# A two-layer graph attention block on eight cores: every engine's calls and all loads in a new order

## The edit

The calls in the five engines' lists and the loads on SyncE stand in another order. No call is added, removed or changed. The start of each list and the end are shown; the middle is reordered in the same way.

```diff
 # SyncE
+            load_xt(0)
             load_w(0)
-            load_xt(0)
+            load_w(1)
             sp.dma_start(W_last_t_sb, W_last_t).then_inc(s_wt, 16)
-            load_w(1)
             load_w(2)
+            load_w(3)
+            load_xt(2)
             load_xt(1)
-            load_w(3)
...
 # ScalarE, start and end
+            xt_high()
             w_high(0)
-            xt_high()
             w_high(1)
+            xw_copy(0)
             score_weights_copy()
             w_high(2)
-            xw_copy(0)
+            scores_low(0)
...
+            pt2_copy(4)
             ot_copy(3)
-            pt2_copy(4)
+            o_exps(4)
             relu(3)
-            o_exps(4)
             ot_copy(4)
 # VectorE, start
             split_a()
+            xt_low()
             score_weights_v(0)
-            mask()
-            xt_low()
             score_weights_v(1)
             score_weights_v(2)
+            mask()
             f_copy(0)
...
 # VectorE, end
-            norm_2(0)
...
+            stats_2(1)
+            norm_2(0)
             spread_g2(4)
             sums_2(3)
-            stats_2(1)
             scores_2(4)
             o_finish(3)
             sums_2(4)
             add_out(2)
             stats_1(2)
+            o_finish(4)
+            norm_2(1)
             gamma_1(2)
-            o_finish(4)
             residual_1(2)
             stats_2(2)
             stats_1(3)
-            norm_2(1)
+            stats_1(4)
             gamma_1(3)
-            stats_1(4)
+            gamma_1(4)
             residual_1(3)
-            gamma_1(4)
+            residual_1(4)
             stats_2(3)
-            residual_1(4)
 # TensorE, start
             warm_scores(1)
+            warm_scores(1)
+            warm_early(1)
             warm_early(1)
             warm_early(1)
             warm_scores(1)
             a_spread()
             warm_scores(1)
             warm_early(1)
+            first_product(0)
             score_weights_last()
-            warm_early(1)
-            warm_scores(1)
-            first_product(0)
             first_product(1)
             score_terms(0)
...
 # TensorE, end
+            att2_transpose(4)
             out_transpose(3)
-            att2_transpose(4)
+            attend_2(4)
             ffn_in(3)
-            attend_2(4)
+            out_transpose(4)
             ffn_add(3)
+            ffn_in(4)
             ffn_out(3)
-            out_transpose(4)
-            ffn_in(4)
             ffn_add(4)
             ffn_out(4)
```

More of the change, by code:

```diff
@@ L238, in load_x @@
                 sp.dma_start(x_sb[:, c * G:(c + 1) * G], x_nodes[c - 1]).then_inc(s_x[c], 16)
+            load_xt(0)
             load_w(0)
-            load_xt(0)
+            load_w(1)
             sp.dma_start(W_last_t_sb, W_last_t).then_inc(s_wt, 16)
-            load_w(1)
             load_w(2)
+            load_w(3)
+            load_xt(2)
             load_xt(1)
-            load_w(3)
             sp.dma_start(Wo_raw, W_out).then_inc(s_wo, 16)
             load_x(1)
-            load_xt(2)
             load_xt(3)
@@ L252, in _ @@
             load_x(2)
-            load_x(3)
+            sp.dma_start(rows3_sb, rows3).then_inc(s_rows3, 16)
             sp.dma_start(w12_sb, w12).then_inc(s_w12, 16)
             sp.dma_start(xr, x_rows).then_inc(s_xr, 16)
-            sp.dma_start(rows3_sb, rows3).then_inc(s_rows3, 16)
+            load_x(3)
             for j in range(len(RUNS)):
@@ L345, in _ @@
             w_low(2)
-            zeros()
             wo_low(0)
             w_low(3)
+            zeros()
             wo_low(1)
+            x_low(1)
             spread_late_f2(3)
+            x_low(2)
             wo_low(2)
-            wo_low(3)
-            x_low(1)
             h_low(0, 0)
@@ L356, in _ @@
             h_low(0, 2)
-            x_low(2)
             less_max(3)
+            wo_low(3)
+            h_low(0, 3)
             spread_late_f2(4)
-            h_low(0, 3)
             add_beta()
@@ L364, in _ @@
             h_low(1, 2)
+            add_b2(0)
+            h_low(1, 3)
             x_low(3)
-            h_low(1, 3)
-            add_b2(0)
             h_low(2, 0)
@@ L372, in _ @@
             h_low(2, 3)
+            h_low(3, 0)
+            add_b2(1)
             inverse_2(0)
-            h_low(3, 0)
             h_low(3, 1)
-            add_b2(1)
             h_low(3, 2)
             h_low(3, 3)
+            inverse_1(1)
+            inverse_2(1)
             add_b2(2)
-            inverse_1(1)
             add_b2(3)
-            inverse_2(1)
             inverse_1(2)
             add_b2(4)
+            inverse_2(2)
             inverse_1(3)
-            inverse_2(2)
             inverse_1(4)
@@ L536, in _ @@
             act.dma_start(a_sb, a_rows).then_inc(s_arow, 16)
+            xt_high()
             w_high(0)
-            xt_high()
             w_high(1)
+            xw_copy(0)
             score_weights_copy()
             w_high(2)
-            xw_copy(0)
+            scores_low(0)
             w_high(3)
-            scores_low(0)
             wo_high(0)
-            xw_copy(1)
             scores_low(1)
             exp_1(0)
+            xw_copy(1)
+            exp_1(1)
+            x_high(1)
             wo_high(1)
+            pt_copy()
+            xw_copy(2)
+            xw_copy(3)
             wo_high(2)
[L551 to L556, removed]
             exp_1(2)
@@ L559, in _ @@
             h_exps(0, 0)
+            h_ramp(0, 0)
             h_exps(0, 1)
-            h_ramp(0, 0)
-            h_ramp(0, 1)
-            h_high(0, 0)
             pt_high(2)
             h_exps(0, 2)
+            h_ramp(0, 1)
             h_ramp(0, 2)
+            h_exps(0, 3)
+            h_high(0, 0)
+            h_ramp(0, 3)
+            wo_columns_high()
+            y_high(1, 0)
             h_high(0, 1)
-            wo_columns_high()
-            h_exps(0, 3)
             h_high(0, 2)
-            h_ramp(0, 3)
-            y_high(1, 0)
+            y_high(1, 1)
+            wo_high(3)
+            exp_1(3)
             h_high(0, 3)
-            y_high(1, 1)
-            exp_1(3)
-            x_high(3)
             h_exps(1, 0)
+            h_ramp(1, 0)
             h_exps(1, 1)
+            h_ramp(1, 1)
             pt_high(3)
-            h_ramp(1, 0)
-            h_ramp(1, 1)
+            h_exps(1, 2)
+            h_ramp(1, 2)
             w_copy(0, 0)
-            h_exps(1, 2)
+            h_exps(1, 3)
             w_copy(0, 1)
[L585 to L588, removed]
             h_ramp(1, 3)
             y_high(2, 0)
+            h_high(1, 0)
+            y_high(2, 1)
+            h_high(1, 1)
+            exp_2(0)
             h_high(1, 2)
-            y_high(2, 1)
+            x_high(3)
             h_high(1, 3)
-            exp_2(0)
             pt2_copy(0)
+            o_exps(0)
+            h_exps(2, 0)
             exp_1(4)
-            h_exps(2, 0)
             h_exps(2, 1)
+            ot_copy(0)
             h_ramp(2, 0)
-            o_exps(0)
+            h_exps(2, 2)
             h_ramp(2, 1)
             pt_high(4)
-            h_exps(2, 2)
-            ot_copy(0)
+            h_high(2, 0)
+            h_exps(2, 3)
+            w_copy(1, 1)
+            h_ramp(2, 2)
+            relu(0)
+            h_ramp(2, 3)
             w_copy(1, 0)
-            h_high(2, 0)
-            h_ramp(2, 2)
             h_high(2, 1)
[L609 to L612, removed]
             h_high(2, 2)
@@ L615, in _ @@
             y_high(3, 1)
+            exp_2(1)
             h_high(2, 3)
-            exp_2(1)
             pt2_copy(1)
+            o_exps(1)
             h_exps(3, 0)
@@ L621, in _ @@
             h_ramp(3, 0)
-            o_exps(1)
             h_exps(3, 1)
@@ L625, in _ @@
             w_copy(2, 1)
+            ot_copy(1)
             h_high(3, 0)
-            ot_copy(1)
-            h_high(3, 1)
             h_exps(3, 2)
@@ L631, in _ @@
             exp_2(2)
+            h_high(3, 1)
             relu(1)
             h_exps(3, 3)
+            pt2_copy(2)
+            h_ramp(3, 3)
             h_high(3, 2)
-            h_ramp(3, 3)
-            pt2_copy(2)
             h_high(3, 3)
@@ L640, in _ @@
             ot_copy(2)
+            exp_2(3)
             w_copy(3, 1)
-            exp_2(3)
             pt2_copy(3)
@@ L893, in _ @@
             split_a()
+            xt_low()
             score_weights_v(0)
-            mask()
-            xt_low()
             score_weights_v(1)
             score_weights_v(2)
+            mask()
             f_copy(0)
             spread_f2(0)
+            f_copy(1)
             spread_f2(1)
-            f_copy(1)
             spread_f2(2)
@@ L905, in _ @@
             shift_1(1)
+            scores_1(2)
             softmax_1(0)
-            scores_1(2)
             softmax_1(1)
+            f_copy(2)
             shift_1(2)
-            f_copy(2)
             pt_copy()
@@ L913, in _ @@
             h_finish(0, 0)
```

(195 more changed lines are left out.)

## The computation

```python
def _gat_heads(x, adj, W, a):                      # x [B,N,F], W [H,F,O], a [H,2O]
    Wh = jnp.einsum('bnf,hfo->bhno', x, W)
    f1 = jnp.einsum('bhno,ho->bhn', Wh, a[:, :O]);  f2 = jnp.einsum('bhno,ho->bhn', Wh, a[:, O:])
    e = leaky(f1[:, :, :, None] + f2[:, :, None, :])            # slope 0.01
    attn = softmax(where(adj > 0, e, -1e9))
    return jnp.einsum('bhnm,bhmo->bhno', attn, Wh)

h   = elu(_gat_heads(x, adj, W_heads, a_heads))    # 4 heads of 256, put side by side
out = elu(_gat_heads(h, adj, W_out[None], a_out[None])[:, 0])
y   = maximum(out @ w1 + b1, 0) @ w2 + b2 + out
x   = layernorm(x + layernorm(y) * gamma + beta)   # x is (128, 64, 256) f32
```

## Baseline

| what | value |
|---|---|
| time, median of 3 runs | 117.03 us (116.81 to 117.14) |
| span of the profiled execution (slowest core, core 3) | 116.3 us |
| spans of the eight cores | 113.8 to 116.3 us; median 114.5 us |
| mean granted TensorE clock | core 3: 0.969; the other cores 0.976 to 0.987 |
| TensorE busy | 103.4 us, 89% |
| VectorE busy | 86.0 us, 74% |
| ScalarE busy | 72.2 us, 62% |
| GpSimd busy | 61.4 us, 53% |
| chain that ended last, by engine | PE 68%, DVE 15%, DMA 6%, issue 4%, ACT 4% |

### Profiler output for the unedited kernel

One profiled execution on the slowest core, in us unless ns is written; L12 is line 12 of the kernel. 1 busy time (PEld: TensorE's weight loads), 2 busy tenths in 40 slices (PEclk: granted clock), 3 DMA queues, 4 the chain that ended last, 5 costly groups with the idle time before them and its releaser, 6 DMA issues.

```text
span 116.3 us, 2106 instructions; the slowest of 8 cores (113.8 to 116.3 us)
## 1 busy us (share of the span) xinstructions
PE 103.4 (89%) x734; PEld 96.2 (83%) x734; DVE 86.0 (74%) x230; ACT 72.2 (62%) x148; POOL 61.4 (53%) x56
## 2 busy tenths in 40 slices
PE   5969999998999999999999999999999999885300
PEld 5969997998899999799999989999979996755100
DVE  4279058996768667668969669989944799899890
ACT  4404319998998359978398997378797246333000
POOL 4306608329979999399604650620925540441640
PEclk9997699999999999999999999999999999999985
DMA  3879999995000000000000000000200000000204
GB/s 99 205 247 364 287 364 311 342 355 200 0 0 6 0 3 0 0 6 0 0 0 0 0 6 0 0 6 0 92 1 0 0 0 6 6 0 0 90 0 180
DMA packets 3195, 9.23 MB, mean 79 GB/s; under 512 B 360, under 2 KB 624, under 8 KB 2800
## 3 DMA queue, kind: packets, MB, share of 16 engines
q1 hardware_dynamic: 3168, 9.08, 23.8%
q10 hardware_dynamic: 16, 0.01, 0.0%
HBM read 8.04 MB, written 1.05 MB: 78 GB/s over the span
## 4 chain that ended last, share of the span: by engine, by line
PE 68%; DVE 15%; DMA 6%; issue 4%; ACT 4%; SPq 1%; POOL 1%; DVEq 0%
PE ps L1160 6%; PE ps L1154 6%; PE ps L1155 6%; DMA W_last_t_sb<-in_W_last_t 6%; PE ps L1116 5%; PE ps L1127 4%; PE ps L1128 4%; PE ps L1135 4%; PE ps L1102 4%; PE ps L1229 3%; PE ps L1213 3%; PE ps L1064 3%; PE ps L1031 3%; DVE xr L888 3%; PE ps L1041 3%
## 5 line engine op out<-in xcount | busy, mean ns | idle before, releaser
L313 POOL TENSOR_TENSOR h_lo<-h_full,h_hi 128x512 fp32r<-128x512 f32 x16 | 21.0, 1322 | 11.5 <-ACT h_hi L396 11.5
L1154 PE MATMUL ps<-Wo_hi,h_hi 128*128 128x258 f32 x64 | 17.0, 292 | 0.0
L1155 PE MATMUL ps<-Wo_lo,h_hi 128*128 128x258 f32 x64 | 16.4, 283 | 0.0
L779 DVE SCALAR_TENSOR_TENSOR h_full<-h_full,ps 128x512 f32<-128x512 f32 x16 | 10.8, 685 | 7.3 <-ACT h_full L481 7.3
L1127 PE MATMUL ps<-Y_hi,W_hi 128*128 128x256 f32 x48 | 12.6, 290 | 0.0
L1160 PE MATMUL ps<-Wo_hi,h_lo 128*128 128x258 f32 x64 | 12.5, 297 | 0.0
L1128 PE MATMUL ps<-Y_hi,W_lo 128*128 128x256 f32 x48 | 12.2, 282 | 0.0
L1154 PEld LDWEIGHTS ps<-Wo_hi,h_hi 128*128 128x128 f32 x64 | 12.1, 189 | 0.0
L322 POOL TENSOR_TENSOR place_x<-place_x,rows_sb 128x512 f32<-128x512 f32 (+1 forms) x5 | 5.6, 1113 | 12.5 <-DVE place_x L819 7.4
L1155 PEld LDWEIGHTS ps<-Wo_lo,h_hi 128*128 128x128 f32 x64 | 12.1, 189 | 0.0
L481 ACT ACTIVATE h_full<-h_full,ones 128x512 f32<-128x512 f32 x16 | 11.4, 723 | 0.2
(11 more groups left out here) (134 smaller groups left out, 298.3 us busy)
## 6 DMA issues: line engine op xcount, KB each, us to landing
place_x<-in_x_nodes SPq DMA_DIRECT2D x3, 512.0 KB, 15.3
place_xT<-in_x_cols SPq DMA_DIRECT2D x4, 256.0 KB, 9.2
place_Wo<-in_W_out SPq DMA_DIRECT2D x1, 1024.0 KB, 9.9
place_Wot<-in_W_out_t SPq DMA_DIRECT2D x1, 1024.0 KB, 13.8
xr<-in_x_rows SPq DMA_DIRECT2D x1, 1024.0 KB, 18.8
place_W<-in_W SPq DMA_DIRECT2D x3, 256.0 KB, 7.0
out<-xr SPq DMA_DIRECT2D x3, 256.0 KB, 2.0
w_sb<-in_w SPq DMA_DIRECT2D x1, 512.0 KB, 16.8
```

The costliest lines, as they stand in the source:

```text
L313: g_.tensor_sub(h_lo[:, h], h_full[:, h], h_hi[:, h].bitcast(F32)).then_inc(h_lo_s, 1)
L779: v_.scalar_tensor_tensor(h_full[:, h], h_full[:, h], -1.0, ps[:, h], ALU.mult, ALU.max).then_inc(h_elu, 1)
L1154: mm(place, h_hi[:, h, n], Wo_hi[:, h * OT + i], start=h == 0 and i == 0, stop=False)
L1155: mm(place, h_hi[:, h, n], Wo_lo[:, h * OT + i], start=False, stop=False)
```

## On the chip

New time over old: 0.9878, so faster.

| | before | after |
|---|---|---|
| time, median of 5 runs each | 117.03 us | 115.69 us |
| ratio of the undisturbed runs | | 0.9878, 95% interval 0.9835 to 0.992 |
| median span of the undisturbed cores of the profiled execution | 114.3 us | 113.2 us |

The change made the kernel 1.2% faster, 1.4 us of 117 by the ratio.

What follows compares the result with a forecast made beforehand. TensorE was taken as busy nearly all the time from about 14 to 100 us, VectorE as full from 100 us. 117.03 less 1.5 for the start, with the end even, gave 115.5 us, 8 times in 10 between 113.8 and 117.4.

Steps and rivals of the forecast that it cites:

- The start, counted as 1.5 us: First 14 us: new order of first products and loads lets TensorE keep full clock on the slowest core; 1.5 us gained.
- The wait for the last head's weights: Start, TensorE: 0.93 us standing for W_last_t, to be filled by `first_product(0)`; worth up to 0.93 us, mostly discounted.
- That low clock in part: TensorE, 10 to 14 us: granted clock 0.55 and 0.60; staying at full clock instead gives 1.7 us.
- The middle, "can win little": About 14 to 100 us: TensorE is busy nearly all the time, so reordering the same products can win little.
- The end, "comes out even": From 100 us: about 0.4 us of VectorE idle comes out, against 0.4 us lost by moving `norm_2(0)`; no net gain.
- That the last run would be brought forward: End: `attend_2(4)` and `o_finish(4)` no longer wait behind other calls, so the last run reaches its statistics some 0.9 us earlier.
- That VectorE is full and only about 0.4 us of idle time can come out: VectorE from 100 us on: it is full, so only its idle pieces, about 0.4 us, come out.
- The price of moving `norm_2(0)`, counted as 0.4 us lost: `norm_2(0)`, 1.63 us in the chain of waits, moves from about 81 us to just ahead of the last scores; 0.4 us lost.

Runs made afterwards that it cites:

- run 2: Not a follow-up run: the third run of the work inside the kernel, its calls carrying index 2, such as `add_out(2)` and `residual_1(2)`; no time or ratio of its own.
- run 4: Not a follow-up run: the last run of the work inside the kernel, its calls carrying index 4, such as `attend_2(4)` and `o_finish(4)`; no time or ratio of its own.
- run 3: Not a follow-up run: the part of the work inside the kernel whose calls carry index 3, such as `ffn_out(3)` and `stats_1(3)`; no time or ratio of its own.

## Review

### Why the prediction was right in its number and wrong in its sum

115.5 us was predicted and 115.69 us measured, but the way there was another one. That the two agree is luck: the start, counted as 1.5 us, gave 0.16, while the middle and the end, which stand in the sum as nothing, gave 0.48 and 0.82. The main cause of the gain is the order of the end: from the end of the third run's sum to VectorE's last instruction an undisturbed core takes 11.89 us instead of 12.71, and with the end's order changed alone the kernel ran at 0.9919 of the time before (0.9875 to 0.9962).

- **The start, counted as 1.5 us: wrong.** The step that failed took the trace of the slowest core as the usual one. Its granted clock fell to 0.55 and 0.60 from 10 to 14 us, and its score terms began at 14.06 us; but the other seven cores of the same execution show full clock there and began them at 11.07 to 12.28 us. Their span was 113.8 to 114.7 us against 116.3 of that one. In every timed execution whose spans are on record the time is 1.7 to 1.9 us above the longest span, so the 117.03 us from which the 1.5 us were taken go with a longest span of about 115.2 us (an estimate) and do not hold this core's loss. On full-clock cores the new start gains 0.16 us in the median, and with the start changed alone the middle became 0.65 us longer and the median span rose from 114.3 to 115.2 us. The wait for the last head's weights did go, as foretold. It was 0 to 0.71 us on the other seven cores, and a wait of up to 0.95 us ahead of the first products came in its place on some.
- **That low clock in part: open.** With the old start, one core fell to a clock of 0.50, the lower of the two levels (1.2 of 2.4 GHz), between 9 and 14 us in three of six profiled executions, and that core had the latest start; with the new one none of 16 cores did in two executions. On those three cores TensorE had stood 0.93 to 1.03 us for the last head's weights just before, but two cores that stood 1.00 and 2.03 us there kept the full clock. In 12 of the 24 executions of the kernel before that were timed beside the new order of the end, a core with a mean clock of 0.972 or less took 115.5 us or longer; with the new start that is 1 of 9, but the mean does not say where the clock fell. This is too little to say that the new order prevents it, or what it is worth in the time.
- **The middle, "can win little": too low.** TensorE is busy there nearly all the time, which was right, but it had two waits of 0.39 and 0.21 us that its waits list shows, and the new order has neither. With the middle's order changed alone the stretch took 86.45 us instead of 86.89 on two cores. On three more it took 89.69 to 90.66, as a VectorE call there started behind a GpSimd call and was held up by it, and in the whole change one of eight cores lost 3 us so: a risk that the prediction did not see.
- **The end, "comes out even": wrong, and with the start the main error.** That the last run would be brought forward was right: its `ffn_out(4)` ends 6.46 us behind the third run's sum instead of 7.65. That VectorE is full and only about 0.4 us of idle time can come out was right as to the idle: a wait of 0.38 us was there and went. What failed is the step from "full" to "cannot get shorter": the same calls kept VectorE busy for 11.28 us instead of 11.69 (summed over the timelines, overlaps counted once). The statistics and gammas of runs 3 and 4 now more often follow a call that they do not depend on, and overlap with it (two gammas of 0.48 us each take 0.86 us together), which is 0.28 us over the statistics and gammas of the stretch. That is read from the traces; no run changes the pairing alone. The residual of run 2 fell from 1.34 to 0.88 us as it no longer meets GpSimd's addition, but `norm_2(1)` met it instead and rose from 0.73 to 1.14 us, so that nearly cancels.
- **The price of moving `norm_2(0)`, counted as 0.4 us lost: wrong in sign.** It was taken at its length in the old place. There it ran into GpSimd and took 1.72 us ahead of run 2's scores; at its new place it takes 0.73 us, and the wait of 0.21 us ahead of `att2_transpose(2)`, in whose chain it stood, is gone.

The gammas of runs 3 and 4, core 0 before and core 0 after:

```profile
106.04 0.48 DVE L865 SCALAR_TENSOR_TENSOR place_Wot<-ps,mv,rows_sb 128x256 f32<-128x256 f32 x1
...
108.09 0.48 DVE L865 SCALAR_TENSOR_TENSOR place_Wot<-ps,mv,rows_sb 128x256 f32<-128x256 f32 x1
```

```profile
105.73 0.86 DVE L865 SCALAR_TENSOR_TENSOR place_Wot<-ps,mv,rows_sb 128x256 f32<-128x256 f32 x2
```

`norm_2(0)` on VectorE at the old place, core 0 before, and GpSimd beside it:

```profile
79.22 1.72 DVE L888 TENSOR_SCALAR xr<-xr,mv,rs 128x256 f32<-128x256 f32 x2
```

```profile
79.51 2.57 POOL L313 TENSOR_TENSOR h_lo<-h_full,h_hi 128x512 fp32r<-128x512 f32 x2 [2.75 <-ACT h_hi L396]
```

The same norms at the new place, core 0 after:

```profile
93.30 0.73 DVE L888 TENSOR_SCALAR xr<-xr,mv,rs 128x256 f32<-128x256 f32 x2
```

The gain of the end belongs to no single list. With VectorE's list of the end changed alone the stretch took 12.95 us, as the elu of run 4 waited 0.90 us for ScalarE; with the other engines' lists changed alone it took 12.79 us on seven of eight cores, as VectorE waited 0.50 us for the feed-forward product of run 3, and the kernel ran at 1.0052, part of which may be a fall of the granted clock to 0.50 on one core. Only both together gave 11.89.

### What to carry to other kernels

Look at all cores before taking a row of the slowest one as the limit: a stretch that only one of eight shows is not what an order of calls can win on the others. Cut the trace at instructions that every core has and compare the stretches; here the end repeats to 0.01 us and the middle to 0.2 or 0.3, and a change of one part can be read even where whole times scatter. Look at the cores that are left out, too: the new order gave some of them a collision that costs 3 us. A full engine at the end of a kernel can still get shorter by pairing independent calls (about 0.28 us here), and a call costs more where it meets GpSimd's (two norms 1.72 us instead of 0.73). Here a new order of one engine paid only when the engines that feed it were reordered with it.

### What the runs showed of the hardware

Some VectorE and GpSimd calls hold each other up, and which of them starts first decides who waits. A multiplication of 128x256 took 0.43 us alone and 1.36 us when it started 0.10 us behind a GpSimd subtraction of 1.18 us. VectorE, core 0 before, and GpSimd:

```profile
18.50 1.36 DVE L753 TENSOR_TENSOR e_all<-e_all,z 128x256 f32<-128x256 f32 x1
21.04 0.43 DVE L753 TENSOR_TENSOR e_all<-e_all,z 128x256 f32<-128x256 f32 x1
```

```profile
18.40 1.18 POOL L286 TENSOR_TENSOR Wo_lo<-place_Wo,Wo_hi 128x512 fp32r<-128x512 f32 x1
```

The multiplication ends about 0.28 us behind the subtraction's end (19.86 against 19.58 us), less than the 0.43 us it takes alone, so most of it was held up until the subtraction was done. Beside a GpSimd memset the same multiplication kept its 0.42 us (core 0 after, at 18.57 us). The Trainium skill, "SBUF — State Buffer", section "Who interferes with whom", says that a VectorE instruction with two SBUF inputs contends with a GpSimd instruction that reads SBUF, and that the one that starts later is blocked until the other is done; the trace agrees, 18.40 before 18.50 us. Both orders of start show in two cores of the new kernel. VectorE and GpSimd, core 0 after:

```profile
20.02 0.68 DVE L734 SCALAR_TENSOR_TENSOR e_all<-e_all 128x512 f32<-128x512 f32 x1
```

```profile
20.43 1.32 POOL L286 TENSOR_TENSOR Wo_lo<-place_Wo,Wo_hi 128x512 fp32r<-128x512 f32 x1
```

The same of core 2, after:

```profile
20.41 1.69 DVE L734 SCALAR_TENSOR_TENSOR e_all<-e_all 128x512 f32<-128x512 f32 x1
```

```profile
20.36 1.19 POOL L286 TENSOR_TENSOR Wo_lo<-place_Wo,Wo_hi 128x512 fp32r<-128x512 f32 x1
```

Where VectorE started first, GpSimd's subtraction took 1.32 us instead of 1.19; where GpSimd started 0.05 us ahead, VectorE's call took 1.69 us instead of 0.68, the calls behind it met GpSimd too, and the core ended 3 us later than its neighbours. An order of calls therefore also chooses which VectorE call meets which GpSimd call, and a shift of a few tenths of a microsecond can exchange them.
